# Two bursts of constant matmuls taken out ahead of the attentions of a transformer's second layer

## The edit

The calls of `constant_matmuls` ahead of the loops of stage q (24 matmuls into bank 4) and of stage z (20 matmuls into bank 6) are dropped, with their two counts. The waits around them stay, and so do the bursts ahead of the experts and of the end.

```diff
-WARM_Q = 24
 WARM_EXPERTS = 14
-WARM_Z = 20
 WARM_F = 22
...
             pe.wait_ge(m_act_ready, NT0)
-            constant_matmuls(pe, 4, WARM_Q)
             pe.wait_ge(set_up, 3)
             for stage, u in bodies(ORDER_Q, NQ):
...
             pe.wait_ge(q_s_taken, PAIRS)
-            constant_matmuls(pe, 6, WARM_Z)
             pe.wait_ge(set_up, 4)
             pe.wait_ge(h_quant, TILES)
```

## The computation

```python
h = tokens(x) ; h = concat([cls_tok, h])
h = h + attn0(layernorm(h))
h = h + experts0(layernorm(h))            # 8 experts, the best one

# quantised attention (stage "q" of the kernel)
q = fake_quant(q, s_q, -4, 3) * scale ; k = fake_quant(k, s_k, -4, 3) ; v = fake_quant(v, s_v, -4, 3)
attn = fake_quant(einsum('bhnd,bhmd->bhnm', q, k) / N, s_attn, 0, 7)
h = h + fake_quant(attn @ v, s_after, -4, 3) @ Wproj.T + bproj

# last attention and experts (stage "z", then experts, then the end)
src = layernorm(h)
probs = softmax(gamma * zscore(Q @ K.T * scale))
x = layernorm(src + (probs @ V) @ Wo.T + bo)
h = h + layernorm(x + experts1(x))        # 4 experts, the best two, weighted
```

## The kernel as it stood

| | |
|---|---|
| median of three runs | 899.35 us |
| profiled execution: its time / its span | 897.68 us / 895.8 us |
| mean granted clock of TensorE, share of full speed | 0.884 |
| busy: TensorE / VectorE / GpSimd / ScalarE | 84% / 50% / 41% / 35% |
| L802 (all bursts and their 188 records) | 272 ns median of one matmul record |
| granted clock, 460 to 465 us / 465 to 470 us | 1.00 / 0.57 |

### Profiler output for the unedited kernel

The page is one execution under the profiler, slowest core; times in us unless marked ns, Lnnn a source line. Parts: engine busy times, 40 slices in busy tenths (PEclk is TensorE's granted clock), DMA queues, the critical chain, the costliest instruction groups (busy, mean ns, idle before and its releaser), DMA issues. The chain is left out here.

```text
span 895.8 us, 19988 instructions
## 1 busy us (share of the span) xinstructions
PE 753.9 (84%) x6164; PEld 655.0 (73%) x6165; DVE 449.4 (50%) x1530; ACT 315.7 (35%) x867; POOL 368.3 (41%) x554
## 2 busy tenths in 40 slices
PE   3988788844999996999888899986829999999972
PEld 2766576633999995888767778876728999999861
DVE  3566556545122215789746999996171222222152
ACT  1222222210333322566505666662102333333330
POOL 0343333322344422344214898885104555444210
PEclk9999899866999996699867999995559999999985
DMA  6333722103766614222101122231008666766241
GB/s 204 115 103 95 216 92 74 30 27 87 191 185 182 179 60 115 48 30 31 11 2 27 24 48 62 49 83 37 12 13 214 180 179 181 183 180 174 80 121 45
DMA packets 110778, 88.91 MB, mean 99 GB/s; under 512 B 67761, under 2 KB 95786, under 8 KB 110572
## 3 DMA queue, kind: packets, MB, share of 16 engines
q1 hardware_dynamic: 102412, 71.04, 30.6%
q0 software_dynamic: 5760, 13.77, 4.9%
q10 hardware_dynamic: 2528, 3.12, 1.2%
HBM read 68.02 MB, written 14.39 MB: 92 GB/s over the span
## 5 line engine op out<-in xcount | busy, mean ns | idle before, releaser
L954 ACT ACTIVATE scratch<-banks,scratch 128x128 f32<-128x128 f32 x360 | 99.4, 376 | 195.5 <-PE banks L931 195.5
L940 PE MATMUL banks<-w_sb,scratch 128*128 x720 | 132.6, 335 | 0.0
L940 PEld LDWEIGHTS banks<-w_sb,scratch 128*128 128x128 f32 x720 | 115.5, 190 | 7.0
L901 POOL DMA_INDIRECT results<-scratch,result_of x60 | 59.3, 988 | 142.5 <-DVE scratch L975 138.6
L975 DVE TENSOR_TENSOR scratch<-banks,rows_sb 128x192 f32<-128x192 f32 x60 | 21.5, 358 | 182.7 <-PE banks L940 182.7
L500 ACT ACTIVATE scratch<-banks 96x256 f32<-96x256 f32 (+3 forms) x117 | 42.2, 373 | 142.3 <-PE banks L390 73.0
L925 PE MATMUL banks<-scratch,w_slots 128*128 128x128 f32 x720 | 90.5, 276 | 1.0 <-DMA w_slots<-in_w 1.0
L925 PEld LDWEIGHTS banks<-scratch,w_slots 128*128 128x128 f32 x720 | 85.2, 192 | 1.7 <-DMA w_slots<-in_w 1.7
L890 POOL DMA_INDIRECT scratch<-tokens,token_of x60 | 58.2, 970 | 59.7 <-issue 38.3
L1202 ACT ACTIVATE scratch<-banks,scratch 96x260 f32<-96x260 f32 (+4 forms) x97 | 54.9, 604 | 48.0 <-PE banks L1122 19.6
L1670 ACT ACTIVATE scratch<-banks 96x256 f32<-96x256 f32 (+5 forms) x105 | 40.1, 404 | 72.4 <-PE banks L1587 25.5
(11 more groups left out here) (268 smaller groups left out, 1473.6 us busy)
## 6 DMA issues: line engine op xcount, KB each, us to landing
w_slots<-in_w SPq DMA_DIRECT2D x60, 288.0 KB
w_slots<-in_w SPq DMA_DIRECT2D x180, 96.0 KB
w_sb<-in_w SPq DMA_DIRECT2D x12, 576.0 KB, 4.1
scratch<-in_x_feat SPq DMA_DIRECT2D x16, 384.0 KB, 3.1
tokens<-x_tok SPq DMA_DIRECT2D x17, 192.0 KB
scratch<-results SPq DMA_DIRECT2D x16, 192.0 KB, 3.9
scratch<-scratch ACTq DMA_DIRECT2D x16, 168.0 KB, 2.3
tokens<-x_tok SPq DMA_DIRECT2D x17, 96.0 KB
```

The costliest lines, as they stand in the source:

```text
L901: g.indirect_dma_start(out=y_dram, out_offset=bass.IndirectOffsetOnAxis(ap=RESULT[:, k - 4:k - 3], axis=0), in_=YG[t % 2], in_offset=None) ...
L940: mm = pe.matmul(PS[:, 6 + k2, 0:D], HIDT[k2][:, k], W2[:, bass.ds(e, 1), k].rearrange("p a d -> p (a d)"), start=k == 0, stop=k == FFK - 1)
L954: last = act.activation(HIDT[k2][:, n], PS[:, 2 + 2 * k2 + n // PAIRS_FF, n % PAIRS_FF * P:(n % PAIRS_FF + 1) * P], func, bias=bias[k2][:, ...
```

## A guess before measuring

The prediction took VectorE's set-up, and expert-result loads before the first attention, to set both attentions' starts, not TensorE. It summed 899.35 + 0 (first burst) + 1.3 (second) to about 900.7, and forecast 900.5 us, range 894 to 910.

## Timing with the edit

Change in run time: +1.0%.

With the bursts out the kernel took 911.16 us, the median of 20 runs (902.51 to 915.35). The kernel before, run 20 times beside it, took 903.95 us (895.64 to 915.16; the 899.35 above is of three of these). The ratio is 1.0103, with a 95% interval of 1.0079 to 1.0127; it goes by fast runs alone, which leaves out runs over 1.5% above the fastest of their kernel, here seven of before (909.18 us and up) and none of after. Over all 20 runs of each, the medians differ by 7.2 us, 0.8%. So the kernel became slower by some 7 to 9 us, clear of noise though under 2%. The profiled execution took 902.51 us, the quickest of the 20, with a span of 900.7 us and a mean granted clock of 0.872 (before 0.884). So this pair of traces shows a loss of 4.9 us, not all of it.

A forecast was written before the change was run, and what follows sets the result against it.

The forecast's parts named there:

- The first burst: Ahead of the quantised (first) attention: its only possible use, the clock, does not last, so removing it changes 0 us.
- Neither burst on the path that sets the end: Ahead of both attentions: TensorE then idles 4.70 and 1.39 us for VectorE, which sets the first transposes' starts.
- The opening of the last attention: First transpose, L1507 matmuls and four matmuls behind them run at half clock without the burst: +1.3 us of dependent chain.
- the cost of the second burst's loss: Last attention: only the opening pays, +1.3 us; after that the clock falls in the old kernel as well.
- The rival: First attention: clock comes up some 15 us of work later, about 10.7 us, ending near 911; no own chance given.
- The baseline: Whole kernel before the change: 899.35 us, the starting time of the forecast sum; three times spread from 895.64 to 909.24.

The follow-up runs named there:

- run 20: Not a run's label, part of "run 20 times": the unchanged kernel before, timed 20 times beside the one with both bursts out; median 903.95 us.

## Afterwards

### Why the prediction was wrong

The forecast was 900.5 us, within 894 to 910, and no change that counts; the kernel with both bursts out took 911.16 us, ratio 1.0103 to the kernel before.

**The main cause.** The 20 constant matmuls ahead of the last attention had TensorE at full clock when its first tile came. Without them the first tile opens at half clock (its first transpose took 0.63 us in place of 0.40), and the mean granted clock of a whole run came out lower: none of the 32 runs without this burst's work had more than 0.873, while 15 of the 29 runs with it whose grant is on record had 0.880 or more. Taking out this burst alone gave 911.15 us against 900.55, ratio 1.0103, which is, within the intervals, the whole effect of the change. Leaving 20 matmuls in place but shrinking them to one column by one gave 910.69, ratio 1.0102. So it is the work of the burst, through the granted clock, and not its instructions. The clock gate is on the Trainium skill's page "TensorE: Matmul & The Clock Gate", section "Part 1: The HAM clock gate", which says that TensorE's clock follows how busy it has recently been; the two grants here, 0.50 and 1.00 at the first transpose of the stage, agree. The profile's busy share alone does not tell the clock, though: with the matmuls shrunk, TensorE later shows 15 us without a gap at a grant of 0.50.

**The first burst: right.** It was forecast to be worth nothing, since the clock had fallen to half again before the work came (the first transpose took 0.64 us with it and 0.63 without). With this burst alone out the kernel took 900.97 us against 900.55, ratio 0.9999, interval 0.9959 to 1.0039.

**Neither burst on the path that sets the end: right.** Both ran inside waits for VectorE. Ahead of the last attention TensorE's wait grew from 1.39 to 7.29 us when the burst went. So nothing was to be gained.

**The opening of the last attention: right in mechanism and size.** The forecast was +1.3 us for the first transpose and the matmuls behind it at half clock. The second tile started 5.14 us after the first transpose in place of 3.80, so +1.34.

**The step that failed is the cost of the second burst's loss, put at +1.3 us: the prediction said "after that the clock falls in the old kernel as well" and ended its sum there.** With this burst alone out the loss was 1.03% by the ratio, some 9 us. The clock did fall in both kernels, but they were not the same from there. In the traces of before and after, the old kernel had full clock again through 475 to 480 us (grant 1.00) where the new one had 0.63, and had it to stay from about 490 us against about 500. What half clock costs shows in the fifth tile: 13.06 us with the first burst alone out, where the grant was 0.50, and 8.46 in the kernel before at 1.00. The prediction had such a price in hand, the ratio 1.49/0.87 of eight equal matmuls at half and at full clock, but it did not ask how many more tiles would run at half. Of the 5.85 us that the traces of before and after differ by at the eleventh tile, 1.34 us are the opening and 4.51 us came after it.

**The rival named the right mechanism in the wrong stage.** The strongest way to slower was a clock that comes up some 15 us of work later, at a price of 10.7 us and a time near 911; it was put into the first of the two attentions, where the change did nothing: that stage took 121.22 us after and 122.12 before. This rival got no chance of its own, although its time lay beyond the range, and the last attention was judged by its opening alone. That its 911 meets the measured 911.16 is luck: it was priced in another stage and from a baseline that came out higher.

**The baseline moved too.** The forecast was set on 899.35 us, a median of three runs between 895.64 and 909.24. Over 20 runs it is 903.95. That spread was itself the sign to follow: identical work cannot differ by 13 us unless something is decided anew in each run. It goes with the granted clock: of 17 runs of the kernel before, the nine with a mean grant of 0.882 or 0.884 took 896.81 to 900.55 us, the four with 0.862 or 0.863 took 910.05 to 913.62. With the second burst in place 30 of 49 runs ended under 905 us (12 of 20 and 11 of 17 of the kernel before, 7 of 12 with the first burst out); without it 3 of 32 did (2 of 20 with both out, 1 of 6 with the second out, 0 of 6 with it shrunk). The slowest of 20 runs are alike, 915.16 us before and 915.35 with both out. The burst does not fix the outcome; it shifts the odds.

**What stays open.** Two executions with the second burst in place (the kernel before, and the one with the first burst alone out) were alike up to the fourth tile (17.14 us after the first transpose in both), and then one had full clock to stay at about 26 us after that transpose, the other at about 50. Why a given run goes one way was not settled. The same section of the Trainium skill calls the gate's window free-running, so that the moment of the switch varies from run to run. That the moment varies agrees with that; no run here shows the window, nor that a difference of some 24 us comes from it. Nor was it tried how the odds move with a longer burst or one that ends later.

### What to carry to other kernels

Judge a filler burst in an idle stretch by the granted clock at the first instruction behind it. Ahead of the last attention that was still full, and the burst bought 7 to 11 us between medians for 5.98 us of otherwise idle TensorE; ahead of the first attention it had already fallen, and the burst bought nothing that 12 runs could show. These are two bursts of one kernel, not a rule. A burst's worth is not only what the first instructions save; where a TensorE-bound pipeline starts behind it, read how many tiles run at half clock before the clock returns. Where the times of one kernel spread by more than a per cent, compare many runs, and find the stretch that carries the spread before pricing any change near it.

### What the runs showed that was not expected

TensorE can show as busy without a gap and stay at half clock: with the second burst's matmuls shrunk to one column by one, the windows from 500 to 515 us show 5.00 of 5 us busy at a grant of 0.50, and the grant rises only within the next one (0.80). A full busy share in the profile is no promise of the full clock.

Most of the difference between the five traced executions, one of each kernel, sits in one stretch, from the first to the eleventh tile of the last attention (77.64 to 89.90 us), while all the rest stays within 819.02 to 822.71 us, although the clock also rises and falls at different times in the quantised attention.
